# Attention, router and dispatch in one stage by groups of batches; expert rows weighted and added to DRAM by scatters

## The chip, the cores and the metric

The kernel runs on one core of a Trainium2 chip. The metric is the device time of one execution in microseconds. The core has five engines that run side by side, each with its own queue of instructions in order: TensorE (PE, with the weight load as PEld), VectorE (DVE), ScalarE (ACT), GpSimd (POOL) and SyncE (SP). They meet only at semaphores. SP and ACT issue plain DMAs; GpSimd issues the indirect ones. SBUF has 128 partitions, PSUM eight banks of 128 x 512 fp32.

## The reference

Inputs are x (8, 64, 256, 4) and token ids x_txt (8, 128). Two encoders give 256 and 128 rows of 256 numbers for each of 8 batches, together N = 3072 rows h. Then

```
h = concat([tok(x), txt(x_txt)], axis=1)           # (8, 384, 256)
h = h + attn(layernorm(h))                         # cumulative softmax attention
h = h + moe(layernorm(h))                          # this and the line above: the changed part

# attn, per row, u = layernorm(h)*gamma + beta
q, k, v = u@Wq + bq, u@Wk + bk, u@Wv + bv
pq = cumsum(softmax((q@Wqa + bqa)/16) * q) / (1..384)
mk = pq * k
pk = cumsum(softmax((mk@Wka + bka)/16) * mk) / (1..384)
attn = pk * v

# moe: 8 experts, the 2 best of each row, capacity 960 rows an expert
logits = xf @ w_g;  topv, topi = top_k(logits, 2);  probs = softmax over the two
rank of a row in its expert: all first choices in row order, then all second choices
rows with rank >= 960 are dropped
out = sum over kept choices of prob * (gelu(xf @ c_fc[e]) @ c_proj[e])
```

## The kernel before, in words

Rows stand in tiles of 128: three tiles a batch, 24 in all, kept in SBUF as hidden (Hs). The program is a row of phases, and between two phases all engines meet: tok_phase, txt_phase, attn_phase, router_phase, expert_phase.

attn_phase (L970) folds Wq and Wqa into one matrix (L1026 to L1039), then loops over 8 batches. Each engine has a written order. TensorE's body (L1099): transposes and projections of batch b+1 woven with the query sums, transposes, key logits and key sums of batch b. Each projection fills two banks, and VectorE adds the biases while it copies them out (add_biases, L1200, L1203 and L1204). VectorE also takes maxima, weighs, multiplies and norms; GpSimd only raises variances to -0.5 (L1020).

router_phase (L1266) norms all 24 tiles, transposes them (L1338), multiplies by the gate weights (L1344), and then VectorE picks the two best experts and computes slots for all 24 tiles at once in about forty small chained operations (L1385 to L1423). GpSimd then issues 48 indirect scatters (L1325), one for each choice and tile, which copy normed rows to their slots in the DRAM tensor dispatched. That tensor was cleared by four DMAs (L1313). VectorE makes the low half of expert 0's weights meanwhile (L1432).

expert_phase (L1435) takes 16 steps, two for each of 8 experts, with 480 rows a step in four blocks of 120 (TH = 4). In a step x_expert is loaded (L1484), transposed (L1533) and split into a high and a low part (L1617, L1620). The up product takes three passes (L1547), gelu on ScalarE (L1597) and its split (L1599, L1634) follow, then the down product (L1562), four row blocks that use two banks in turn. TensorE's order is up(n+1), columns(n+2), down(n). VectorE's is split_gelu(n+1), columns_out(n+2), rows_out(n). Each row block is copied out (L1610) and each step stored to expert_out (L1496). The weights of the next expert are split in pieces between (L1589, L1628).

The line that ties the down product to the copies, L1559, is this: before block t TensorE waits until block t-1 of the count has been copied, one block behind, so block 2 waits for the copy of block 0.

```
pe.wait_ge(g["ye_done"], START + n * TH + (t - 1))
```

After the last step GpSimd gathers, for each tile, the two expert rows of every token (48 gathers, L1522), VectorE multiplies each by its weight and adds it to hidden (L1649, L1651), and SP stores the tile (L1511).

Of the kernel before, what the change touches and what calls it, by code (L numbers as in the profile page):

```python
# [40 lines left out]
C_ALL = C_EOQ + 2  # L41
# [20 lines left out]
def program(nc, a, out):  # L62
    with ExitStack() as ctx:
# [19 lines left out]
        phases = [tok_phase, txt_phase, attn_phase, router_phase, expert_phase]  # L83
        s["xd"] = nc.dram_tensor("dispatched", [SLOTS + TOPK * N, D], F32, kind="Internal").ap()
        s["yd"] = nc.dram_tensor("expert_out", [SLOTS, D], F32, kind="Internal").ap()
        s["out_stats"] = sb("out_stats", [P, NT, 6])
        s["scatter_at"] = sb("scatter_at", [P, TOPK * NT], I32)
        s["gather_at"] = sb("gather_at", [P, TOPK * NT], I32)
        s["mix_weights"] = sb("mix_weights", [P, TOPK, NT])
# [37 lines left out]
        attn_mem, txt_mem, expert_mem = ExitStack(), ExitStack(), ExitStack()  # L127

        def shared(mem, *shape):
            return mem.enter_context(nc.sbuf_tensor(*shape))  # L130
        s["attn_w"] = dict(W=shared(attn_mem, "a_w", [P, DC, 4, D], F32), WKA=shared(attn_mem, "a_wka", [P, DC, D], F32), WQA=shared(attn_mem, "a_wqa", [P, DC, D], F32),
                           BI=shared(attn_mem, "a_bias", [P, 4, D], F32), BKA=shared(attn_mem, "a_bka", [P, D], F32), COL=shared(attn_mem, "a_cols", [P, 3, DC], F32))
        s["txt_w"] = [dict(qkv=shared(txt_mem, f"w_qkv{p}", [P, DC, 3, D], F32), wc=shared(txt_mem, f"w_c{p}", [P, DC, D], F32), w1=shared(txt_mem, f"w_1{p}", [P, DC, M], F32),
                           w2=shared(txt_mem, f"w_2{p}", [P, MC, D], F32), vec=shared(txt_mem, f"w_vec{p}", [P, 5, D], F32), b1=shared(txt_mem, f"w_b1{p}", [P, MC], F32)) for p in range(2)]
        for f, made in built:
            if f is attn_phase:
                txt_mem.close()
            if f is router_phase:
                attn_mem.close()
# [32 lines left out]
def load_attn(sp, s):  # L172
    a, done, w = s["a"], s["attn_phase"]["aw_load"], s["attn_w"]
    for i, n in ((0, "Wq"), (2, "Wk"), (3, "Wv")):
        sp.dma_start(w["W"][:, :, i, :], a["L0_attn_" + n].rearrange("(c p) n -> p c n", p=P)).then_inc(done, 16)
    sp.dma_start(w["WQA"][:], a["L0_attn_Wqa"].rearrange("(c p) n -> p c n", p=P)).then_inc(done, 16)
    sp.dma_start(w["WKA"][:], a["L0_attn_Wka"].rearrange("(c p) n -> p c n", p=P)).then_inc(done, 16)
    for i, n in enumerate(("bq", "bqa", "bk", "bv")):
        sp.dma_start(w["BI"][:, i, :], a["L0_attn_" + n].partition_broadcast(P)).then_inc(done, 16)
    sp.dma_start(w["BKA"][:], a["L0_attn_bka"].partition_broadcast(P)).then_inc(done, 16)  # L180
# [789 lines left out]
def attn_phase(s, made):  # L970
    sem = s["sem"]
    if made is None:
        names = ["aw_load", "wqT_tr", "wqT_done", "fold_mm", "aw_ready", "aw_rep", "avar_done", "arstd_done", "u_done", "gt_tr", "gt_done",
                 "aproj_done", "kv_done", "max1_done", "exp1_done", "wq_done", "cum1_done", "m_done", "t2_tr", "mt_done", "klog_done",
                 "kl_done", "max2_done", "exp2_done", "kw_done", "cum2_done", "attn_out", "attn_chain", "attn_waited"]
# [3 lines left out]
    tri, ones = s["tri"], s["ones"]  # L979
    W, WKA, WQA, BI, BKA, COL = (s["attn_w"][x] for x in ("W", "WKA", "WQA", "BI", "BKA", "COL"))  # L980
    WQT = sb("a_wqT", [P, DC, D])
    BQR = sb("a_bq_rep", [P, DC, P])
    U = sb("a_u", [P, 2, TPB, D])
    GT = sb("a_gT", [P, TPB, DC, P])
    QA = sb("a_qa", [P, 2, TPB, 2, D])
    KV = sb("a_kv", [P, 2, TPB, 2, D])
    WQ = sb("a_weighted_q", [P, TPB, D])
    Mx = sb("a_mixed", [P, TPB, D])
    MT = sb("a_mixedT", [P, TPB, DC, P])
    KL = sb("a_klog", [P, TPB, D])  # L990
    KW = sb("a_weighted_k", [P, TPB, D])
    TM = sb("a_tmp", [P, TPB, D])
    ST = sb("a_st", [P, TPB, 6])
    MV = sb("a_mv", [P, TPB, 2])
    VE = sb("a_ve", [P, TPB])
    RS = sb("a_rs", [P, TPB])
    NM = sb("a_negmax", [P, 2, TPB])
    SM = sb("a_sum", [P, 2, TPB])
    SCALE = float(D) ** -0.5

    def turn_bank(u, use):

        return (3, 5)[(u + use) % 2]

    def steps(eng, before, body):

        before()
        with eng.Fori(0, B // 2 - 1) as bp:
            for u in range(2):
                body(bp * 2 + u, u, None)  # L1010
        for b in (B - 2, B - 1):
            body(b, b % 2, b)

    blk = nc.Block()
    with blk:
        @blk.gpsimd
        def _(pool):
            with pool.Fori(0, B) as b:
                pool.wait_ge(g["avar_done"], START + b + 1)
                nc.gpsimd.tensor_tensor(out=RS[:], in0=VE[:], in1=K[:, C_NHALF:C_NHALF + 1].to_broadcast([P, TPB]), op=ALU.pow).then_inc(g["arstd_done"], 1)  # L1020

        @blk.tensor
        def _(pe):
            pe.wait_ge(g["aw_load"], START + 16 * 13)

# [13 lines left out]
            pe.wait_ge(g["aw_ready"], START + 4)  # L1039

            def rows_to_columns(b, u, j):
                n = b * TPB + j
                pe.wait_ge(g["u_done"], START + n + 1)
                pe.wait_ge(g["gt_done"], START + n)
                for c in range(DC):
                    last = nc.tensor.transpose(ps[:, 2, c * P:(c + 1) * P], U[:, u, j, c * P:(c + 1) * P], ident)
                last.then_inc(g["gt_tr"], 1)

            def project(b, j):
                n = b * TPB + j  # L1050
                pe.wait_ge(g["gt_done"], START + n + 1)

                pe.wait_ge(g["kv_done"], START + n - min(j, 1))
                for i in range(2):
                    for c in range(DC):
                        last = nc.tensor.matmul(ps[:, (6 if j == 1 else 0) + i, :], GT[:, j, c, :], W[:, c, 2 * i:2 * i + 2, :].rearrange("p i n -> p (i n)"), start=(c == 0), stop=(c == DC - 1))  # L1056
                last.then_inc(g["aproj_done"], 1)

            def running_sum(b, j, bank, src, ready):

                pe.wait_ge(g[ready], START + b * TPB + j + 1)
# [4 lines left out]
            def mixed_transpose(b, j):  # L1066
                n = b * TPB + j
                pe.wait_ge(g["m_done"], START + n + 1)
                pe.wait_ge(g["mt_done"], START + n)
                for c in range(DC):  # L1070
                    last = nc.tensor.transpose(ps[:, 4, c * P:(c + 1) * P], Mx[:, j, c * P:(c + 1) * P], ident)
                last.then_inc(g["t2_tr"], 1)

            def query_sum(b, u, j):

                if j < 2:
                    pe.wait_ge(g["attn_out"], START + b * TPB - 1 + j)
                else:
                    pe.wait_ge(g["m_done"], START + b * TPB + 1)
                running_sum(b, j, turn_bank(u, j), WQ, "wq_done").then_inc(g["cum1_done"], 1)  # L1080

            def key_logits(b, u, j):
                pe.wait_ge(g["mt_done"], START + b * TPB + j + 1)
                if j < 2:
                    pe.wait_ge(g["m_done"], START + b * TPB + j + 2)
                else:
                    pe.wait_ge(g["kl_done"], START + b * TPB + 1)
                for c in range(DC):
                    last = nc.tensor.matmul(ps[:, turn_bank(u, TPB + j), 0:D], MT[:, j, c, :], WKA[:, c, :], start=(c == 0), stop=(c == DC - 1))
                last.then_inc(g["klog_done"], 1)  # L1090

            def key_sum(b, u, j):
                if j < 2:
                    pe.wait_ge(g["kl_done"], START + b * TPB + j + 2)
                else:
                    pe.wait_ge(g["attn_out"], START + b * TPB + 1)
                running_sum(b, j, turn_bank(u, 2 * TPB + j), KW, "kw_done").then_inc(g["cum2_done"], 1)

            def body(b, u, fixed):  # L1099

                more = fixed is None or fixed < B - 1
                if more:
                    rows_to_columns(b + 1, 1 - u, 0)
                    rows_to_columns(b + 1, 1 - u, 1)
                    project(b + 1, 0)
                for j in range(TPB):
                    query_sum(b, u, j)
                if more:
                    rows_to_columns(b + 1, 1 - u, 2)
                for j in range(TPB):  # L1110
                    mixed_transpose(b, j)
                    if j == 0 and more:
                        project(b + 1, 1)
                for j in range(TPB):
                    key_logits(b, u, j)
                if more:
                    project(b + 1, 2)
                for j in range(TPB):
                    key_sum(b, u, j)

            def before():
                for j in range(TPB):
                    rows_to_columns(0, 0, j)
                for j in range(TPB):
                    project(0, j)

            steps(pe, before, body)
# [576 lines left out]
```

## Time and profile before

| | us |
|---|---|
| median of three runs | 1549.26 (1548.67 to 1550.08) |
| the profiled execution | 1550.27 |
| its span, first to last instruction | 1548.5 |
| TensorE busy | 1242.7 (80%) |
| VectorE busy | 823.0 (53%) |
| ScalarE busy | 481.0 (31%) |
| GpSimd busy | 187.0 (12%) |

The span is what the trace covers; everything below is told in microseconds from its start. A busy share is an average over phases that have different limits, so the phases have to be looked at one by one.

### The profile page before, as it was taken

What the parts mean: (1) busy time and instruction counts of PE and PEld (TensorE: products, weight loads), DVE (VectorE), ACT (ScalarE), POOL (GpSimd) and SP (SyncE); (2) the same over time, 40 slices, a digit from 0 to 9 for tenths busy, and PEclk for the clock granted to TensorE, in tenths of its full rate; (3) what the DMA queues carried; (4) which work ended last, traced back from release to release, by engine and by line L of the source; (5) the groups of instructions that cost most, each with busy time, mean ns of one, the idle gap of its engine ahead of it and who ended that gap; (6) DMA issues with size and microseconds to landing.
All of it is one profiled execution on the core that took longest, in us unless ns stands there. A gap on an engine that the chain in (4) does not pass through costs nothing. (4 is left out here: it accounts for less than half of the span.)

```text
span 1548.5 us, 19288 instructions
## 1 busy us (share of the span) xinstructions
PE 1242.7 (80%) x7115; PEld 900.5 (58%) x7115; DVE 823.0 (53%) x1853; ACT 481.0 (31%) x1063; POOL 187.0 (12%) x225
## 2 busy tenths in 40 slices
PE   5885789999999999998688887630399999999910
PEld 3663456565657575654445555520289999999910
DVE  2785455665747474755467776440154544554323
ACT  1110334334343424332122222220153553454300
POOL 2000000110101010101100000127200000000056
PEclk9886689999999999999899999555599999999965
DMA  3062000003000300000000000602233323332134
GB/s 89 21 204 52 1 1 1 1 1 100 1 1 11 90 1 1 1 1 0 1 1 0 0 0 1 258 21 102 79 93 98 101 66 106 93 85 74 27 109 148
DMA packets 58450, 78.91 MB, mean 51 GB/s; under 512 B 10752, under 2 KB 50816, under 8 KB 57856
## 3 DMA queue, kind: packets, MB, share of 16 engines
q1 hardware_dynamic: 51792, 63.83, 13.7%
q0 software_dynamic: 4992, 13.64, 2.9%
q8 instruction: 54, 0.88, 0.2%
q10 hardware_dynamic: 1584, 0.33, 0.1%
q14 instruction: 28, 0.23, 0.0%
HBM read 52.62 MB, written 25.17 MB: 50 GB/s over the span
## 5 line engine op out<-in xcount | busy, mean ns | idle before, releaser
L862 DVE TENSOR_REDUCE neg_max<-banks 128x8 f32<-128x1024 f32 x64 | 78.3, 1223 | 132.0 <-PE banks L565 132.0
L1562 PE MATMUL banks<-w_proj_hi,gelu_hi 128*120 128x256 f32 x512 | 144.2, 282 | 0.0
L1562 PE MATMUL banks<-w_proj_hi,gelu_lo 128*120 128x256 f32 x512 | 143.3, 280 | 0.0
L1562 PE MATMUL banks<-w_proj_lo,gelu_hi 128*120 128x256 f32 x512 | 142.9, 279 | 0.0
L1634 DVE TENSOR_TENSOR gelu_lo<-gelu_raw,gelu_hi 128x480 fp32r<-128x480 f32 x128 | 84.3, 659 | 89.9 <-ACT gelu_hi L1599 89.9
L623 PE MATMUL banks<-h1T,w 128*128 128x512 f32 x256 | 126.7, 626 | 0.5 <-ACT h1T L769 0.5
L1597 ACT ACTIVATE gelu_raw<-banks 128x480 f32<-128x480 f32 x128 | 71.5, 559 | 167.5 <-issue 159.8
L634 PE MATMUL banks<-w,ff1T 128*128 128x256 f32 x512 | 121.4, 384 | 0.8 <-ACT ff1T L775 0.8
L634 PEld LDWEIGHTS banks<-w,ff1T 128*128 128x128 f32 x512 | 94.5, 190 | 17.8 <-issue 4.6
L1547 PE MATMUL banks<-x_expertT_hi,w_fc_hi 128*128 128x480 f32 x256 | 98.4, 384 | 5.4 <-issue 5.4
L1547 PE MATMUL banks<-x_expertT_hi,w_fc_lo 128*128 128x480 f32 x256 | 98.8, 386 | 0.0
L1547 PE MATMUL banks<-x_expertT_lo,w_fc_hi 128*128 128x480 f32 x256 | 98.2, 384 | 0.0
L765 ACT ACTIVATE probsT<-banks 128x512 f32<-128x512 f32 x128 | 69.5, 595 | 88.1 <-PE banks L583 88.1
L1522 POOL DMA_INDIRECT w_raw<-expert_out,gather_at x48 | 45.7, 952 | 400.3 <-DMA expert_out<-y_rows 385.9
L1562 PEld LDWEIGHTS banks<-w_proj_lo,gelu_hi 128*120 128x120 f32 x512 | 93.1, 182 | 0.0
L1562 PEld LDWEIGHTS banks<-w_proj_hi,gelu_lo 128*120 128x120 f32 x512 | 93.0, 182 | 0.0
L1562 PEld LDWEIGHTS banks<-w_proj_hi,gelu_hi 128*120 128x120 f32 x512 | 92.8, 181 | 0.0
L579 PE MATMUL banks<-qT_masked,kT 32*128 32x256 f32 x512 | 84.7, 421 | 9.7 <-ACT shiftT L757 9.7
L565 PE MATMUL banks<-kT_masked,qT 32*128 32x256 f32 x512 | 77.4, 422 | 13.2 <-ACT qT_masked L750 13.2
L1056 PE MATMUL banks<-a_w,a_gT 128*128 128x512 f32 x192 | 87.9, 603 | 0.0
L1533 PE MATMUL banks<-consts,x_expert 120*128 120x120 f32 x128 | 16.6, 275 | 81.3 <-DMA x_expert<-dispatched 81.3
L1610 DVE COPY y_rows<-banks 120x256 f32<-120x256 f32 x64 | 27.0, 423 | 99.4 <-PE banks L1562 99.4
(216 smaller groups left out, 2369.5 us busy)
## 6 DMA issues: line engine op xcount, KB each, us to landing
w<-in_L_txt_W SPq DMA_DIRECT2D x8, 1024.0 KB, 8.3
w_raw<-in_L_ffn_c_fc SPq DMA_DIRECT2D x8, 1024.0 KB, 6.7
w_raw<-in_L_ffn_c_proj SPq DMA_DIRECT2D x8, 1024.0 KB, 7.0
dispatched<-zeros SPq DMA_DIRECT2D x4, 1920.0 KB, 13.4
x_expert<-dispatched SPq DMA_DIRECT2D x16, 480.0 KB, 4.6
expert_out<-y_rows SPq DMA_DIRECT2D x16, 480.0 KB, 3.6
out<-hidden SPq DMA_DIRECT2D x24, 128.0 KB, 1.9
tok_x<-in_x SPq DMA_DIRECT2D x8, 256.0 KB, 3.4
```

Of the source, the lines that this page charges most:

```text
L565: last = nc.tensor.matmul(ps[:, BA + x, c * 256:(c + 1) * 256], QT[r:r + 32, c, j * P:(j + 1) * P], K2[r:r + 32, c, j, :, :].rearrange("p ...
L579: nc.tensor.matmul(ps[:, BB + x, c * 256:(c + 1) * 256], KT[r:r + 32, c, j * P:(j + 1) * P], Q2[r:r + 32, c, j, :, :].rearrange("p e l -> ...
L623: last = nc.tensor.matmul(ps[:, BD[m % 2], :], w_of(t)["w1"][:, c, m * P:(m + 1) * P], h1T[:, c, :], start=(c == 0), stop=(c == DC - 1))
L634: last = nc.tensor.matmul(ps[:, BD[j % 2], 0:D], F1T[:, m, j * P:(j + 1) * P], w_of(t)["w2"][:, m, :], start=(m == 0), stop=(m == MC - 1))
L765: nc.scalar.activation(PR[:, n % 2, x, :], ps[:, BB + x, :], ACT.Exp).then_inc(g["exp_done"], 1)
L862: ch.link(nc.vector.tensor_reduce(out=NM[:], in_=ps[:, BA:BA + 2, :].rearrange("p b (i l) -> p (b i) l", i=4), op=ALU.max, axis=AX.X, nega ...
L1056: last = nc.tensor.matmul(ps[:, (6 if j == 1 else 0) + i, :], GT[:, j, c, :], W[:, c, 2 * i:2 * i + 2, :].rearrange("p i n -> p (i n)"), s ...
L1522: pool.indirect_dma_start(out=GA[:, i % R, k, :], out_offset=None, in_=s["yd"], in_offset=bass.IndirectOffsetOnAxis(ap=GI[:, k * NT + i:k ...
L1547: last = nc.tensor.matmul(ps[:, FCB[m % 4], 0:HALF], FC[e % 2][x][:, c, m * P:(m + 1) * P], XT[y][:, h, c, :], start=((c, x, y) == (0, 0, ...
L1562: last = nc.tensor.matmul(ps[0:CT, 5 + t % 2, 0:D], GH[x][:, h, m, t * CT:(t + 1) * CT], PJ[e % 2][y][:, m, :], start=((m, x, y) == (0, 0, ...
L1597: nc.scalar.activation(G4[:, m % 4, :], ps[:, FCB[m % 4], 0:HALF], ACT.Gelu).then_inc(g["gelu_done"], 1)
L1634: nc.vector.tensor_tensor(out=GH[1][:, n % 2, m, :], in0=G4[:, m % 4, :], in1=GH[0][:, n % 2, m, :].bitcast(F32), op=ALU.subtract).then_in ...
```

## The change

Four phases instead of five: attn_phase and router_phase become mid_phase. What it does, part by part:

- *Attention.* The biases are no longer added by VectorE. The three bias vectors are cut into three bf16 parts on three partitions once (BR, BP, ROWS), and TensorE adds them with one K=3 product in front of each projection and each key-logit product. Maxima, exponentials and weighing read PSUM directly; ScalarE copies keys and values out and scales them by 1/position (kv_out); ScalarE also norms the rows (normed, x_rows).
- *Router.* Batch b-1 is normed, transposed and multiplied by the gate weights inside iteration b of the attention loop. Picks, weights and slots run for a group of batches: (0,1), (2,3), (4,5), (6), (7), in the iteration after the group's last batch. First choices fill an expert's slots from the front, second choices from the back.
- *Dispatch.* GpSimd scatters a group as soon as its slots are known. A row now carries four more numbers: its token's index, its first expert and both weights (ROW = 260). Hidden rows are also stored to a DRAM tensor, acc.
- *Experts.* meta(n) reads the extra columns of a step's rows: index and weight. rows_out multiplies each row by its weight. GpSimd adds every block of 120 rows to acc with an accumulating scatter, each behind the landing of the one before.
- *End.* The gathers and adds go. acc is copied to out by four DMAs, two from SP's and two from ACT's queue, once all 64 adds have landed.

The core of the diff:

```
+GROUPS = ((0, 1), (2, 3), (4, 5), (6,), (7,))
+ROW = D + 4
 # TensorE, project(n) and key_logits(n)
+    nc.tensor.matmul(ps[:, bank, :], onesB[0:3, :], ROWS[:, i * 2 * D:(i + 1) * 2 * D], start=True, stop=False)
...
+    nc.tensor.matmul(ps[:, bank, 0:D], onesB[0:3, :], ROWS[:, 4 * D:5 * D], start=True, stop=False)
 # TensorE, iteration b of the merged stage
+    u_columns(n1); u_columns(n1 + 1); project(n1)
+    query_sum x3; x_columns(batch b-1) x3; u_columns(n1 + 2)
+    mixed_columns(n0); project(n1 + 1); mixed_columns(n0 + 1); mixed_columns(n0 + 2)
+    gate_logits(b - 1); key_logits x3; project(n1 + 2); key_sum x3; ranks(group of b - 1)
 # VectorE, iteration b
+    row_max1(n0 + 2); weigh_q(n0 + 2); row_max1(n1); shift3(b - 1); mix x3; weigh_q(n1); stats1(b + 2)
+    row_max1(n1 + 1); row_max2 x3; weigh_q(n1 + 1); weigh_k x3; weight_lo(b); picks(group of b - 1)
+    shift1(b + 2); add_out x3; add_rows x3; stats3(b); weights, slots(group of b - 1)
 # GpSimd
+    pool.wait_ge(g["xd_zeroed"], START + 64)
+    for b in range(B):
+        if b + 2 < B: rstd1(b + 2)
+        if b in (3, 5, 7): scatter((b - 3) // 2, 0, its tiles)
+        if b in (4, 6): scatter((b - 4) // 2, 1, its tiles)
+        rstd3(b)
+    scatter(2, 1); then for groups 3 and 4: both choices
 # in scatter(i, k): a group's first choices wait for every earlier second choice
+    if k == 0 and n0 > 0: pool.wait_ge(g["sw_second"], 16 * n0)
 # expert_phase, VectorE
-    dve.wait_ge(g[f"y_stored{h}"], START + 16 * (n // 2))
+    if n >= 2: dve.wait_ge(g["sw_added"], 16 * TH * (n - 1))
-    nc.vector.tensor_copy(YO[:, h, t, :], ps[0:CT, 5 + t % 2, 0:D])
+    nc.vector.tensor_scalar(out=YO[:, h, t, :], in0=ps[0:CT, 5 + t % 2, 0:D], scalar1=WT[:, h, 2, t:t + 1], ...)
+def meta(n):
+    if n >= 2: dve.wait_ge(g["sw_added"], 16 * TH * (n - 1))
+    two scalar_tensor_tensor, a copy and an add on (120, 4): weight and token index
 # expert_phase, VectorE's loop
     for n in range(STEPS):
         split_gelu(n + 1); columns_out(n + 2); rows_out(n)
+        meta(n + 2)
 # expert_phase, GpSimd
+    for n in range(STEPS):
+        for t in range(TH):
+            i = n * TH + t
+            pool.wait_ge(g["ye_done"], START + i + 1)
+            if i > 0: pool.wait_ge(g["sw_added"], 16 * i)
+            pool.indirect_dma_start(out=s["acc"], out_offset=(TI[:, n % 2, t:t + 1]), in_=YO[:, n % 2, t, :],
+                                    compute_op=ALU.add).then_inc(g["sw_added"], 16)
 # the end, SP (i = 0, 1) and ACT (i = 2, 3)
+    wait_ge(g["sw_added"], 16 * STEPS * TH)
+    dma_start(out[i * (N // 4):(i + 1) * (N // 4), :], s["acc"][i * (N // 4):(i + 1) * (N // 4), :])
```

## Rows read from the trace of the kernel before

**Rows 1.** Table by stretch: us, length, busy us (x instructions) per engine, clock, DMA.
```profile
785.40:956.05 170.65, 142.10 (x505) 86.02 (x503) 127.45 (x335) 47.15 (x147) 5.10 (x6) 1.00 0.00 0
956.05:974.30 18.25, 11.35 (x42) 8.17 (x42) 12.05 (x34) 4.54 (x15) 0.00 (x0) 0.91 0.00 0
974.30:1035.00 60.70, 35.48 (x148) 29.66 (x148) 26.97 (x92) 19.03 (x51) 7.40 (x2) 0.51 0.42 165
1035.00:1103.30 68.30, 0.00 (x0) 0.00 (x0) 4.57 (x3) 0.00 (x0) 48.11 (x48) 0.50 0.27 92
1141.50:1478.65 337.15, 337.13 (x2312) 315.98 (x2310) 163.78 (x286) 151.24 (x279) 0.00 (x0) 1.00 0.29 81
1478.65:1548.50 69.85, 0.00 (x0) 0.00 (x0) 23.69 (x49) 0.00 (x0) 45.68 (x48) 0.54 0.47 142
```

**Rows 2.** The chain that ended last: start us, us, what.
```profile
1445.73 10.46 PE banks L1547 x48
1456.19 22.46 PE banks L1562 x192
...
1542.52 2.78 DMA w_raw<-expert_out,gather_at
```

**Rows 3.** Timeline of the dispatch: start us, us, engine, line, operation.
```profile
1036.40 1.83 POOL L1325 DMA_INDIRECT dispatched<-x_norm,scatter_at  x1 [0.30 <-issue]
1037.32 2.28 DVE L1432 TENSOR_TENSOR w_proj_lo<-w_raw,w_proj_hi 128x2048 fp32r<-128x2048 f32 x1
...
1096.54 0.96 POOL L1325 DMA_INDIRECT dispatched<-x_norm,scatter_at  x1 [0.30 <-issue]
1103.35 7.15 SPq L1484 DMA_DIRECT2D x_expert<-dispatched  x3
```

**Rows 4.** Timeline of the attention prologue.
```profile
764.86 0.42 DVE L1182 TENSOR_SCALAR a_wka<-a_wka 128x512 f32<-128x512 f32 x1
```

**Rows 5.** Groups of instructions by line, 785.4 to 956.05 us.
```profile
L1203 DVE TENSOR_TENSOR a_qa<-banks,a_bias 128x512 f32<-128x512 f32 x22 | 15.1, 686 | 9.8 <-PE banks L1056 9.8
```

**Rows 6.** Timeline of TensorE in the first attention batch.
```profile
787.15 3.60 PE L1056 MATMUL banks<-a_w,a_gT 128*128 128x512 f32 x8
790.58 0.59 PE L1064 MATMUL banks<-a_weighted_q,consts 128*128 128x256 f32 x2
...
801.60 1.10 PE L1089 MATMUL banks<-a_wka,a_mixedT 128*128 128x256 f32 x4 [1.33 <-DVE a_klog L1239]
```

**Rows 7.** Timeline of the router: gate products, then two of the slot operations.
```profile
986.37 3.42 PE L1344 MATMUL banks<-w_gate,r_rowsT 128*128 128x8 f32 x16
...
1033.29 0.21 DVE L1420 TENSOR_TENSOR slots_scatter<-slots_scatter,consts 128x48 f32<-128x48 f32 x1
1033.54 0.21 DVE L1421 TENSOR_TENSOR slots_scatter<-slots_scatter,slots 128x48 f32<-128x48 f32 x1
```

**Rows 8.** DMA issues: count, KB each, median us from issue to landing.
```profile
w_raw<-in_L_ffn_c_proj SPq DMA_DIRECT2D x8, 1024.0 KB, 7.0
...
dispatched<-x_norm,scatter_at POOLq DMA_INDIRECT x48, 2.4
w_raw<-expert_out,gather_at POOLq DMA_INDIRECT x48, 2.8
```

**Rows 9.** Timeline of VectorE in one expert step.
```profile
1300.56 0.69 DVE L1628 TENSOR_TENSOR w_proj_lo<-w_raw,w_proj_hi 128x512 fp32r<-128x512 f32 x1
1301.16 1.22 DVE L1617 CAST x_expertT_hi<-banks 128x480 fp32r<-128x480 f32 x2
...
1303.42 0.41 DVE L1610 COPY y_rows<-banks 120x256 f32<-120x256 f32 x1
1304.86 0.42 DVE L1610 COPY y_rows<-banks 120x256 f32<-120x256 f32 x1 [1.02 <-PE banks L1562]
1307.69 0.42 DVE L1610 COPY y_rows<-banks 120x256 f32<-120x256 f32 x1 [2.40 <-PE banks L1562]
```

**Rows 10.** Line L1313, the four DMAs that clear dispatched.
```profile
DMA to landing us min/median/max: 6.0/13.4/19.9
```

More of the change, by code:

```diff
@@ L997, in attn_phase @@
+    RS = sb("a_rs", [P, 2, TPB])
+    SH = sb("a_shift", [P, 2, TPB])
+    ST3 = sb("r_st", [P, TPB, 6])
+    MV3 = sb("r_mv", [P, TPB, 2])
+    VE3 = sb("r_ve", [P, TPB])
+    RS3 = sb("r_rs", [P, TPB])
+    SH3 = sb("r_shift", [P, TPB])
     NM = sb("a_negmax", [P, 2, TPB])
     SM = sb("a_sum", [P, 2, TPB])
[L999 to L1012, printed above, removed]
+    RC = sb("a_recip", [P, 2, TPB])
@@ new lines, in mid_phase, with group_of @@
+    W1P = sb("gap_plus", [P, NG])
+    TOT = sb("first_totals", [P, E])
+    RK = sb("rank", [P, NG, TOPK, E])
+    AT = sb("slot_at", [P, NG, TOPK, E])
+    KO = sb("kept_onehot", [P, NG, TOPK, E])
+    KEPT = sb("kept", [P, NG, TOPK])
+    SL = sb("slots", [P, NG, TOPK])
+    SI = sb("scatter_at", [P, NT, TOPK], I32)
+    B_QA, B_KV, B_TR, B_SUM, B_R = (0, 1), 2, (3, 6), (4, 5), 7
+    R_RANK, R_TOT = 256, 256 + NG * TOPK * E
+    def group_of(b):
+        return next(i for i, x in enumerate(GROUPS) if x[-1] == b) if any(x[-1] == b for x in GROUPS) else None
@@ L1022, in _ @@
+            scatter(2, 1, range(tiles_before(2), tiles_before(3)))
+            for i in (3, 4):
+                for k in range(TOPK):
+                    scatter(i, k, range(tiles_before(i), tiles_before(i + 1)))
+            pool.wait_ge(g["sw_first"], 16 * NT)
+            pool.wait_ge(g["sw_second"], 16 * NT)
         @blk.tensor
@@ L1051, in project @@
                 pe.wait_ge(g["gt_done"], START + n + 1)
-                pe.wait_ge(g["kv_done"], START + n - min(j, 1))
-                for i in range(2):
-                    for c in range(DC):
[L1056 to L1061, printed above, removed]
+                pe.wait_ge(g["wq_done"], START + n - 1)
@@ L1121, in before, with gate_logits @@
[L1121 to L1127, printed above, removed]
+                    last = nc.tensor.transpose(ps[:, x_bank(n), c * P:(c + 1) * P], X3[:, n, c * P:(c + 1) * P], ident)
+                last.then_inc(g["x_tr"], 1)
+            def gate_logits(b):
+                if b == 0:
+                    pe.wait_ge(g["wg_load"], START + 16)
+                done = sum(1 for x in GROUPS if x[-1] < b)
+                pe.wait_ge(g["ranks_read"], START + done)
+                for j in range(TPB):
+                    n = TPB * b + j
+                    pe.wait_ge(g["rt_done"], START + n + 1)
+                    for c in range(DC):
+                        last = nc.tensor.matmul(ps[:, B_R, n * E:(n + 1) * E], XT[:, j, c, :], WG[:, c, :], start=(c == 0), stop=(c == DC - 1))
+                last.then_inc(g["logit_mm"], 1)
@@ new lines, in stats3 @@
+            def stats3(b):
+                for j in range(TPB):
+                    dve.wait_ge(g["attn_out"], START + TPB * b + j + 1)
+                    last = nc.vector.bn_stats(ST3[:, j, :], Hst(Hs, TPB * b + j))
+                ch.link(last)
+                if b >= 1:
+                    dve.wait_ge(g["x_done"], START + TPB * b)
+                dve.sem_inc(g["mid_waited"], 1)
+                for j in range(TPB):
+                    last = nc.vector.bn_aggr(MV3[:, j, :], ST3[:, j, :])
+                ch.link(last)
+                nc.vector.tensor_scalar(out=VE3[:], in0=MV3[:, :, 1], scalar1=EPS, scalar2=None, op0=ALU.add).then_inc(g["var3_done"], 1)
```

883 lines of the change are left out of this document (520 added, 363 removed).

## The prediction

> **What bounds the kernel now.** I read the table by stage first, then the chain that ended last, then the timeline at the seams. The stages are: eight attention batches (785.4 to 974.3 us, behind a prologue), router (to 1035), dispatch (to 1103.3), experts (to 1478.65), gather and mix (to 1548.5) [rows 1]. The reader is to see three kinds. In the batches TensorE is busy 142 of 171 us and one batch takes (956.05 - 785.4) / 7 = 24.4 us. In the expert stage TensorE is busy all of 337 us: 22.5 us a step, sixteen steps. In the router, the dispatch and the last 69.85 us TensorE does little or nothing. The chain names what those last 69.85 us hold: behind the two last down products (22.46 us) come 48 gathers with their adds and stores, of which the last lands 2.78 us from the start of its issue [rows 2]. The dispatch is 48 scatters 1.27 us apart on GpSimd's queue (1035.05 to 1096.54), and x_expert is asked for at 1103.35 [rows 3].
>
> So from the last attention batch to x_expert 129 us pass (974.3 to 1103.35), and 70 us behind the experts. The change attacks both, and puts a new serial queue beside the experts.
>
> **1. The bias rows (prologue).** Before the first transpose VectorE makes the bias rows on three partitions: about ten operations over up to 1280 elements. 512 elements took 0.42 us in one-input form and 0.69 us from PSUM with two inputs [rows 4, 5], so 0.8 to 1.0 and 1.4 us for 1280: 11 us, with nothing beside them. The norms of batches 0 and 1 move under the folding, which returns about 4. With three K=3 products more, batch 0 starts its iteration at 792 instead of 785.4 us: +6.5.
>
> **2. A batch.** TensorE's work now: 24 records for the projections, 3.45 us for eight (787.15 to 790.6), 36 records of 256 columns at 0.215, 12 transposes at 0.107: 10.3 + 7.7 + 1.3 = 19.3 of 24.4 us; the rest is stalls such as the 1.33 us in front of the second key logits [rows 6]. Added: six transposes 0.6; twelve gate records, 0.21 each at the low clock [rows 7], about 1.8; the bias products 1.6. That makes 23.3 even without a stall. I went through the new order by hand and keep 2.1 us of stalls: 1.0 from transpose to column copy, 0.7 because three row transposes share two banks, 0.4 at the third key logits. So 25.4 us a batch, 22.2 for batch 0, which has no previous batch to route. VectorE loses two adds of 0.69 us a tile [rows 5] and more; ScalarE, busy 47 of 171 us [rows 1], takes the copies for nothing. Bounds: 23.3 and 28.
>
> **3. Picks and slots.** They run on VectorE once a group: 24 small operations before add_out, 14 behind stats3, each about 0.23 us from start to start (the slot operations of now: 0.21 each, 0.25 apart) [rows 7]. That is 5.5 and 3.5 us in order ahead of work that TensorE waits for: key_sum of the third tile waits for the first add_out (3.7 us late), the next third query sum for its weigh_q (3 us). Groups 0, 1, 2 cost 6.7 + 6.7 + 3.7 = 17 us up to the start of batch 7's iteration. Batch 7's starts at 792 + 22.2 + 6 x 25.4 + 17 = 984, and its last key sum ends 25 us later, at 1009 (17 us as now, 1 for the gate products, 6 for picks and slots).
>
> **4. What is left of router and dispatch.** 30 of the 48 scatters are issued beside batches 3 to 7 or wait for the end; 18 come behind attention: the second choices of group 2, then groups 3 and 4. GpSimd gets to them 4.9 us behind the last key sum. Six issues of 1.27 us, the landing (2.4 us from the start of an issue [rows 8]), six, a landing, six, a landing: 26.4; then the 4.4 us that lie between the last landing and the request for x_expert now (1096.54 + 2.4 to 1103.35) [rows 3]. 1009 + 35.7 = 1044.6 against 1103.35: **-58.7 us**. The logits and slots of batch 7 are ready 22 us behind the last key sum, just in time. Clearing dispatched (four DMAs, the last landed within 19.9 us [rows 10]) moves under the prologue, where only the reciprocal roots of batch 2, due at 814, wait for it. The 24 new stores of hidden rows to DRAM, 128 KB each, stand in SP's queue, which holds nothing else that is due; the last one's landing, about 2 us, lies under the 18 scatters.
>
> At 1036.40 a scatter's issue took 1.83 us instead of 0.96 while VectorE ran a two-input subtraction of 2.28 us [rows 3]; I add nothing, as an iteration of 25 us hides six issues at either price. [...]
>
> **5. Experts: a new wait.** Each step issues four accumulating scatters, each behind the landing of the one before: 64 in series, each t us. meta(n+2), which stands in VectorE's queue directly behind rows_out(n), waits until *all four of step n* have landed. Queued behind it on VectorE: the eight splits, four weight pieces, four column copies, then rows_out(n+1), whose first row block frees the bank that the third block of down(n+1) needs. From the release: meta 0.85 (four operations of 0.21 [rows 7]), splits and pieces 12 x 0.6 (1300.56 to 1301.16), columns 2.26 (to 1303.42), row block 0.42: 10.7 us [rows 9]. A down product takes 11.23 us, an up product 10.46 [rows 2], transposes 0.8; the row blocks are 2.83 us apart [rows 9]. Unhindered, the first block is therefore out 7.8 us before the end of down(n), so the chain ends 4t - 7.8 behind it; the third block of down(n+1) wants its bank 10.46 + 0.8 + 5.6 = 16.9 behind it. No stall up to 4t - 7.8 + 10.7 = 16.9, t = 3.5. Once TensorE is held up, a chain starts as soon as that 10.7 is over and the step becomes 4t + 10.7 (22.5 needs t = 3.0).
>
> What t is no row shows: no DMA adds to DRAM now. From below: a plain scatter lands 2.4 us from its start; from above, a scatter and a gather one after the other, 2.4 + 2.8 = 5.2 [rows 8]. I take 3.2: the scatter, the 0.4 by which a gather from DRAM is slower, 0.3 for bytes read a second time (48 scatters kept the DMA engines busy 0.27 of 68.3 us, 0.38 us each for reading and writing [rows 1]) and 0.1 for the wait. That lies between the two regimes, and a 1 MB weight load, 7 us to landing [rows 8], lies beside the first scatter of each chain: I price 1 us for each of the 14 steps: **+14 us**. Both ends: 0 at 2.9, 56 at t = 4.0, and at 5.2 it is 56 x 5.2 - 168 = 123.
>
> The Trainium skill says in "Collectives: The Full Stack", section "The bandwidth ceiling: the fold count and why AG ≠ RS ≠ AR", that a DMA add is not slow for its arithmetic but because it reads two sources; no run here shows it yet. By it the 0.38 us of bytes would grow to at most 0.76 and t to 3.3.
>
> **6. The end.** The gathers, adds and stores (69.85 us [rows 1]) go. What is late next: the chain of step 14 runs into that of 15, so the last scatter lands 8t - 19 = 6.6 us behind the last product; then 3.1 MB from DRAM to DRAM in four DMAs on two queues. The clearing wrote 7.9 MB in 20 us [rows 10]: 8 us for 3.1 MB, twice that if reading the DRAM shares the rate; 13 taken, and 1.4 for issue and end. 21 against 69.85: **-48.8**. Bounds 15 and 35.
>
> **Sum.** 1548.5 - 58.7 + 14 - 48.8 = 1455 of span. The profiled execution took 1550.27, 1.8 over its span and 1.0 over the median of the three runs, 1549.26; so 1456.
>
> **Rivals.**
> - *Adds to DRAM are as cheap as scatters* (t under 2.9): no stall, tail 18: 1548.5 - 58.7 - 52 = 1438. For it: the bytes are a sixth of a landing. Against: the add must read DRAM first.
> - *The add chain holds TensorE up moderately* (t 3.5 to 4.3): 56t - 168 of stalls and 8t - 17 of tail make the span 1249 + 64t, 1493 at 3.8. For it: the weight loads on the same engines, the wait after each landing.
> - *The other side:* meta's wait with a dear add. The same line reaches 1548.5 at t = 4.68 and decides from there; at 5.2 the time is 1583, slower than before. For it: every add waits for the whole round trip of the one before, and VectorE stands still meanwhile. Against: two full landings in series would be needed.
> - *The merged stage is no shorter per batch:* 28 us in place of 25.4 and 10 more for groups: 1456 + 18 + 10 = 1484. VectorE's queue is in strict order and now carries the routing too.
>
> **Chances.** Forecast 0.38, cheap add 0.18, moderate hold-up 0.24, long batches 0.10, dear add 0.10. The range 1430 to 1520 leaves out the dear add and half of the extremes; the likeliest case alone has 1440 to 1475. A measurement here tells 0.2% (3 us) from no change. Faster 0.89, same 0.02, slower 0.09.
>
> **What would show it.** Step 5: the landing of the adding scatters, and the period of a step: 22.5, or 4t + 10.7 with an idle gap of TensorE in front of the third row block. Step 4: first x_expert request near 1045. Steps 2, 3: 25.4 us from batch to batch, 3 to 4 us gaps in the iterations with picks. Step 6: about 21 us behind the last product. A t above 4.6, or a batch above 30 us, makes the forecast wrong.

## The result, and the profile after

The changed kernel takes 1681.1 us (1679.9 to 1681.6, four runs) against 1549.6 of the kernel before (1548.7 to 1550.1, four runs): 1.085 times as long, 95% interval 1.084 to 1.086. The forecast was 1456, with a range of 1430 to 1520. The profiled execution has a span of 1679.3 us against 1548.5.

By stretch, after (us, busy time of PE, PEld, DVE, ACT, POOL with the number of instructions, granted clock, DMA share, GB/s), the rows are the attention batches 0 to 7 up to the last key sum, the tail of the dispatch up to the request for x_expert, the experts up to the last product, and the end.

```profile
796.60:1038.60 242.00, 208.90 (x750) 117.90 (x750) 119.72 (x452) 93.24 (x253) 40.37 (x43) 0.93 0.09 30
1038.60:1075.30 36.70, 4.56 (x25) 3.71 (x21) 11.07 (x61) 2.82 (x7) 18.24 (x19) 0.50 0.21 76
1075.30:1647.40 572.10, 396.71 (x2432) 360.89 (x2432) 188.36 (x375) 172.33 (x313) 94.94 (x60) 0.83 0.26 53
1647.40:1679.30 31.90, 0.00 (x0) 0.00 (x0) 0.48 (x1) 0.00 (x0) 6.32 (x4) 0.56 0.42 115
```

The batches run from 796.60 instead of 785.40 us, and beside [rows 1, 3] the account closes. x_expert is requested at 1075.3 instead of 1103.35: -28.0. From there to the last product 572.1 us pass instead of 375.3: +196.8. The end takes 31.9 instead of 69.85: -38.0. The sum is +130.8, the difference of the spans. Two of the three parts got shorter, as intended, and the third took back both and more.

What that third part waits for stands in the chain of work that ended last, here in one step of the experts (start us, us, what):

```profile
1196.89 0.40 DVE shared L1796
1197.29 0.29 issue
1197.58 3.79 DMA mixed_rows<-shared,token_of
...
1201.41 0.74 issue
1202.15 3.74 DMA mixed_rows<-shared,token_of
...
1206.68 3.79 DMA mixed_rows<-shared,token_of
...
1211.26 3.75 DMA mixed_rows<-shared,token_of
1215.01 0.02 issue
1215.04 0.17 DVE weight_of L1804
...
1215.63 0.32 SPq L1672
1215.95 0.05 issue
1216.00 7.23 DMA w_raw<-in_L_ffn_c_proj
...
1223.25 0.02 ACT w_proj_hi L1770
...
1235.04 0.40 DVE shared L1796
1235.44 0.29 issue
1235.73 3.58 DMA mixed_rows<-shared,token_of
```

Here DVE shared L1796 is a row block times its weight, mixed_rows is acc, to which the scatters add, weight_of L1804 is the first operation of meta, and SPq L1672 is the load of a step's rows. Read it as a loop: 1197.58 to 1235.73 is one step, 38.15 us where TensorE's own work is 22.5. Four adds one after the other take 17.4 us, 4.55 apart; meta and the row load's issue 1.0; a weight load 7.2; then 12.5 us of ScalarE and VectorE (gelu, pieces, columns) up to the row block that starts the next four. The weight load stands in the chain because of a wait on SP that the change also adds, in front of a queue in which the weights stand behind the rows. meta_done counts the finished calls of meta:

```
 def rows_in(n):
     if n >= 2:
         sp.wait_ge(g["xe_tr"], START + 2 * n - 2)
+        sp.wait_ge(g["meta_done"], START + n - 1)
```

The two ends of it are in ScalarE's timeline of the same step, and then in TensorE's group on the page (line, out<-in, shapes, count | busy us, mean ns | idle before, releaser):

```profile
1206.51 0.61 ACT L1780 ACTIVATE gelu_hi<-gelu_raw 128x480 fp32r<-128x480 f32 x1
1223.25 0.63 ACT L1770 ACTIVATE w_proj_hi<-w_raw 128x512 fp32r<-128x512 f32 x1 [16.13 <-DMA w_raw<-in_L_ffn_c_proj]
```

```profile
L1728 PE MATMUL banks<-x_expertT_hi,w_fc_hi 128*128 128x480 f32 x256 | 110.4, 431 | 162.7 <-ACT gelu_raw L1778 157.3
```

TensorE's 162.7 idle us are put down to gelu; but gelu waits behind the conversion, the conversion for the DMA, the DMA for meta, and meta for the adds. The chain shows this order, the group does not.

The same load and the same conversion in one step of the kernel before:

```profile
1186.93 0.47 SPq L1492 DMA_DIRECT2D w_raw<-in_L_ffn_c_proj  x1
1201.55 0.62 ACT L1589 ACTIVATE w_proj_hi<-w_raw 128x512 fp32r<-128x512 f32 x1
```

There the load has 14.6 us before ScalarE asks for it, and no wait stands at the conversion. In the changed kernel it has 7.25 (1216.00 to 1223.25), which is the load itself.

### The profile page after: what moved, and what is told of

It reads as the page before. It is cut to its first block and busy times, and to the rows that moved or that the text cites. A ratio compares the mean times of both kernels' runs of the same rounds, so it can differ in the third digit from the quotient of the medians.

```text
span 1679.3 us, 19303 instructions
## 1 busy us (share of the span) xinstructions
PE 1302.3 (78%) x7198; PEld 919.0 (55%) x7198; DVE 778.6 (46%) x1935; ACT 512.4 (31%) x1121; POOL 243.8 (15%) x248
## 3 DMA queue, kind: packets, MB, share of 16 engines
q0 software_dynamic: 11904, 15.31, 5.5%
## 5 line engine op out<-in xcount | busy, mean ns | idle before, releaser
L1728 PE MATMUL banks<-x_expertT_hi,w_fc_hi 128*128 128x480 f32 x256 | 110.4, 431 | 162.7 <-ACT gelu_raw L1778 157.3
L1703 POOL DMA_INDIRECT mixed_rows<-shared,token_of x64 | 101.3, 1582 | 494.4 <-DVE shared L1796 357.7
L1728 PEld LDWEIGHTS banks<-x_expertT_hi,w_fc_hi 128*128 128x128 f32 x256 | 55.1, 215 | 176.4 <-ACT gelu_raw L1778 162.2
L1728 PE MATMUL banks<-x_expertT_lo,w_fc_hi 128*128 128x480 f32 x256 | 107.7, 421 | 0.0
L1728 PE MATMUL banks<-x_expertT_hi,w_fc_lo 128*128 128x480 f32 x256 | 107.3, 419 | 0.0
L1179 PE MATMUL banks<-shared,a_gT 128*128 128x512 f32 x192 | 101.4, 653 | 0.0
L1780 ACT ACTIVATE gelu_hi<-gelu_raw 128x480 fp32r<-128x480 f32 x128 | 77.4, 605 | 4.1
## 6 DMA issues: line engine op xcount, KB each, us to landing
dispatched<-zero_rows SPq DMA_DIRECT2D x4, 1950.0 KB, 12.5
```

What stands on the lines that cost most here:

```text
L1179: last = nc.tensor.matmul(ps[:, bank, :], GT[:, j, c, :], W[:, c, 2 * i:2 * i + 2, :].rearrange("p i n -> p (i n)"), start=False, stop=(c ...
L1703: pool.indirect_dma_start(out=s["acc"], out_offset=bass.IndirectOffsetOnAxis(ap=TI[:, n % 2, t:t + 1], axis=0), in_=YO[:, n % 2, t, :], in ...
L1728: last = nc.tensor.matmul(ps[:, FCB[m % 4], 0:HALF], FC[e % 2][x][:, c, m * P:(m + 1) * P], XT[y][:, h, c, :], start=((c, x, y) == (0, 0, ...
L1780: nc.scalar.activation(GH[0][:, h, m, :], G4[:, m % 4, :], ACT.Copy).then_inc(g["g_hi"], 1)
```

## The experiments

**Four buffers for token and weight.** meta no longer waits for the adds of two steps before.

```
-TI = sb("token_of", [CT, 2, TH], I32);  WT = sb("weight_of", [CT, 2, 3, TH])
+TI = sb("token_of", [CT, 4, TH], I32);  WT = sb("weight_of", [CT, 4, 3, TH])
 # meta(n); every index n % 2 of the two tensors becomes n % 4
-    if n >= 2: dve.wait_ge(g["sw_added"], 16 * TH * (n - 1))
+    if n >= 4: dve.wait_ge(g["sw_added"], 16 * TH * (n - 3))
```

> The change's kernel with token_of and weight_of in four buffers instead of two, so that meta(n) waits only for the adds of step n-4 and no longer for those of step n-2; nothing else is touched (rows_out keeps its own wait for the adds of step n-2). Theory A (the 38.1 us step is an order of waits: the four adds, then meta, then SP's row load, then the 7 us weight load that stands behind it, then the first conversion of ScalarE): with meta released early the load starts early and the row blocks wait for adds that were issued a step before; the adds need 4 x 4.55 = 18.2 us of a step of 22.5, so the step falls to 22.5 to 24 us, x_expert to last product takes 365 to 385 us instead of 572, and the time is 1475 to 1500. Theory B (adds, weight loads and the lower clock are slow beside each other, whatever waits for what): the step stays over 30 us and the time over 1560. Theory A', only the adds' own wait matters and not the weight load behind it: the step is 4t + 10.7 = 29 today and would fall by no more than 6 us, time above 1580.

Measured: 1546.2 us, ratio 0.997 (0.996 to 0.999), a step of 27.5 us. Theory B is out, and so is A', but the time lies 46 us above the range of A. SP and ScalarE in this kernel:

```profile
1295.87 0.32 SPq L1672 DMA_DIRECT2D shared<-dispatched  x1
1296.24 0.54 SPq L1680 DMA_DIRECT2D w_raw<-in_L_ffn_c_proj  x1
1303.91 0.63 ACT L1770 ACTIVATE w_proj_hi<-w_raw 128x512 fp32r<-128x512 f32 x1 [5.22 <-DMA w_raw<-in_L_ffn_c_proj]
```

meta(n) waits for no add now, but it still stands behind rows_out(n-2) in VectorE's queue, so rows and weights are asked for only when the down product is over. ScalarE reaches the conversion two gelus into the up product, and the load needs 7.7 us (1296.24 to 1303.91): 5.2 us of stall a step, about the difference between 27.5 and 22.5.

**Weights ahead of rows in SP's queue.**

```
 for n in range(STEPS):
-    rows_in(n)
     if n % 2 == 1 and 1 <= (n - 1) // 2 < E: weights_raw((n - 1) // 2, 0)
     if n % 2 == 0 and 1 <= (n - 2) // 2 < E: weights_raw((n - 2) // 2, 1)
+    rows_in(n)
```

> The change's kernel with one order turned round: SP issues the raw weights of step n before the expert rows of step n, so that a 1 MB weight load no longer stands in SP's queue behind the wait for meta. All waits are as they were. Theory A: the 7 us load and its surroundings leave the chain that each step runs through, the four adds and meta stay in it; the step goes from 38.1 to about 4t + 10.7 = 29 us, fourteen steps give back some 127 us, and the time is about 1555 (1540 to 1580). Theory B, the load is in the chain only because it is slow beside the adds: the step stays at 36 to 38 us, time above 1650.

Measured: 1562.0 us, ratio 1.008 (1.005 to 1.011), a step of 28.3. The chain of this kernel has no weight load left in it:

```profile
1192.13 0.17 DVE weight_of L1804
...
1201.89 0.40 DVE shared L1796
...
1202.58 3.72 DMA mixed_rows<-shared,token_of
...
1216.23 3.90 DMA mixed_rows<-shared,token_of
1220.12 0.02 issue
1220.15 0.17 DVE weight_of L1804
```

17.5 us of adds, and 10.5 from meta (1192.13) to the first add, where the forecast had 10.7. Theory A holds: swapping the issue order of two DMAs is worth 119 us.

**Both edits.**

> Both edits of the first two runs in one kernel: token_of and weight_of in four buffers, and the raw weights ahead of the expert rows in SP's queue. Ring alone gave a step of 27.5 us, in which ScalarE stood 5.2 us before the first conversion for the weight load that is issued only behind meta; weights first alone gave 28.3 us, near 4 x 4.55 + 10.7 = 28.9. Theory A (one chain of waits, cut by either edit in another place): together nothing waits longer than TensorE's own 22.5 us, and the adds need 18.2 of them; fifteen steps at 22.5 to 23, time 1463 to 1480. Rival (a floor of another kind near 27.5 us, such as adds, loads and row loads beside each other): the step stays at 27 us, time about 1540.

Measured: 1483.7 us, ratio 0.958 (0.956 to 0.960). SP asks for rows every 22.5 us (1262.15, 1284.64, 1307.17), and the stretch of the experts is as long as before the change, with TensorE at 0.98 of its clock instead of 0.83:

```profile
1076.40:1453.00 376.60, 365.16 (x2432) 339.70 (x2432) 190.46 (x376) 171.39 (x313) 101.12 (x61) 0.98 0.40 81
```

The rival floor does not exist. The total is 4 us above my range. Sixteen steps of 22.5 are 360 of the 376.6 us, and behind the last product another 29.2 pass, in which the last adds still run in series. In ScalarE's queue the conversions, which in eleven steps of the changed kernel (1139 to 1558) waited 176 us for weight loads, wait for none here (1127 to 1400). The square of the four runs, 1681.1, 1546.2, 1562.0, 1483.7: either edit takes 119 to 135 us, both 197. They cut one chain, so the gains don't add.

**The addition left out, first alone, then with the weights first.** The scatters write instead of adding; the output then lacks the sum.

```
-    in_=YO[:, n % 2, t, :], in_offset=None, compute_op=ALU.add)
+    in_=YO[:, n % 2, t, :], in_offset=None)
```

> The change's kernel with the scatters of expert rows writing instead of adding (the sum of a token's two expert rows and the residual is thereby left out; the same 64 scatters go one after the other to the same rows). It prices the addition by itself. If the addition is what makes t 4.55 us, t falls to the 2.4 us landing of a plain scatter plus the 0.75 us of waking up, 3.15, and the step from 38.1 to 38.1 - 4 x 1.4 = 32.5 us: time about 1600. If the length of t is the serial round trip and not the addition, t stays above 4.2 and the time above 1665. If VectorE's work or the weight load on the queues makes it, the same: no change.

> Weights first, and the scatters of expert rows writing instead of adding (the sum is left out). Two buffers as in the change's kernel, so meta still waits for the step's four scatters. It tests the formula step = 4t + 10.7 at another t. With t = 3.15 (984 ns of issue, landing 2.4, wake-up 0.75) the step is 23.3 us against 28.3 with t = 4.55; time about 1562 - 14 x 5.1 - 5 = 1485. Rival (the weight load and the row load hold the step, not t): above 26 us, time above 1525.

Measured: 1611.4 us and 1489.1 us. GpSimd, adding (the changed kernel) and then not adding (the first of these):

```profile
1202.15 1.57 POOL L1703 DMA_INDIRECT mixed_rows<-shared,token_of  x1 [2.98 <-DMA mixed_rows<-shared,token_of]
1206.68 1.59 POOL L1703 DMA_INDIRECT mixed_rows<-shared,token_of  x1 [2.96 <-DMA mixed_rows<-shared,token_of]
```

```profile
1226.32 0.98 POOL L1703 DMA_INDIRECT mixed_rows<-shared,token_of  x1 [2.46 <-DMA mixed_rows<-shared,token_of]
1229.77 0.98 POOL L1703 DMA_INDIRECT mixed_rows<-shared,token_of  x1 [2.46 <-DVE shared L1796]
```

t is 4.55 with the addition and 3.44 without. Of the 1.1 between them 0.6 lies in the issue (1.58 against 0.98) and 0.5 in what follows up to the landing (3.8 against 2.65 from the start of the issue). So most of t is the round trip of any serial scatter; my expectation of 3.15 was 0.3 short. The step falls from 38.1 to 33.8, about four times 1.1. With the weights first it is 23.8 against 4 x 3.44 + 10.7 = 24.5, and 28.3 against 28.9 with the addition: the formula holds at both values of t, 0.6 to 0.7 high. Without the addition the links are no longer held by the landing alone: a row block ended 32 of GpSimd's 64 waits in the first of these kernels and 19 in the changed one, 16 of them in each at the start of a step. So 3.44 is read from links like the first line, and TensorE's row blocks come at nearly the same pace in that kernel.

**Bias products left out** (projections and key logits lack their biases).

```
-nc.tensor.matmul(ps[:, bank, :], onesB[0:3, :], ROWS[:, i * 2 * D:(i + 1) * 2 * D], start=True, stop=False)
-nc.tensor.matmul(ps[:, bank, 0:D], onesB[0:3, :], ROWS[:, 4 * D:5 * D], start=True, stop=False)
```

> The change's kernel without the bias products (three rows deep) on TensorE in the attention batches: projections and key logits then lack their biases; the making of the bias rows stays. It tells how much of the 27.4 us of a batch without picks (forecast 25.4) they are. Theory A (0.31 us of their own and 0.2 for the change of kind of product: about 0.5 us in each of six projection halves and 0.4 in each of three key logits): 4.2 us a batch, so 23.2 to 24 us a batch without picks, and x_expert asked for 30 us earlier, at about 1045; time about 1650. Theory B (TensorE waits for VectorE's queue in any case, and the bias products fill the wait): 25.5 to 27 us a batch and x_expert at 1060 to 1072, time 1666 to 1678.

Measured: 1657.8 us; x_expert at 1052.2 instead of 1075.3; a batch without picks takes 23.9 us (816.54 to 840.48) instead of 27.4. So leaving the bias products out gives 3.4 of the 27.4 us. I had expected 4.2, and 30 us in all where it was 23. The third key logits then wait 0.3 us for ScalarE, where the bias products had covered that. In the three batches with picks the gap at the third key sum grew from 3.6 to 4.6 us, and in all three the four records behind it ran at the low clock (2.05, 1.98 and 2.04 us), in the changed kernel in one (1.10, 2.04 and 1.10 us). The first of these batches got only 0.9 us shorter. TensorE in the changed kernel:

```profile
844.83 0.39 PE L1177 MATMUL banks<-a_bias_rows,ones_bf 3*128 3x512 bf16 x1
845.14 1.98 PE L1179 MATMUL banks<-shared,a_gT 128*128 128x512 f32 x4
847.06 0.38 PE L1177 MATMUL banks<-a_bias_rows,ones_bf 3*128 3x512 bf16 x1
```

A K=3 product holds TensorE 0.31 us, and the four fp32 records behind it take 1.92 from start to start, where eight took 3.43 before [rows 6]: 0.5 us for each half projection, not the 0.2 that I had put in the sum.

**The first six scatters of the tail earlier**, with both edits.

```
                 rstd1(b + 2)
...
+                if b == 7:
+                    scatter(2, 1, range(tiles_before(2), tiles_before(3)))
                 rstd3(b)
-            scatter(2, 1, range(tiles_before(2), tiles_before(3)))
```

> As the kernel with both edits, and GpSimd issues the six scatters of group 2's second choices before the reciprocal root of batch 7's hidden rows (it stands still from 1019 to 1042 us in the change's kernel, and these scatters need nothing of batch 7). If the three rounds of six scatters with their landings are what x_expert waits for, 9.6 us, x_expert is asked for 8 to 10 us earlier and the time is that much under the kernel with both edits: 1455 to 1470. Rival (the slots of groups 3 and 4 are ready just in time and hold x_expert instead; slots of group 4 came at 1056): only 0 to 3 us come back.

Measured: 1479.3 us, ratio 0.954 (0.953 to 0.956); x_expert at 1071.0 instead of 1076.4. 5.5 us came back, not 8 to 10: GpSimd then waits for the slots of group 4, as the rival had it in part.

```profile
1051.88 0.96 POOL L1113 DMA_INDIRECT dispatched<-x_norm,scatter_at  x1 [0.30 <-issue]
1057.67 0.96 POOL L1113 DMA_INDIRECT dispatched<-x_norm,scatter_at  x1 [4.83 <-DVE scatter_at L1544]
```

**The picks behind the first add_out**, with both edits.

```
 # VectorE, iteration b
-picks(group of b - 1); shift1(b + 2); add_out x3
+shift1(b + 2); add_out(n0); picks(group of b - 1); add_out(n0 + 1); add_out(n0 + 2)
```

> As the kernel with both edits, and the picks of a group stand behind the first add_out of the batch in VectorE's queue instead of ahead of it. TensorE's third key_sum waited 3.62 us for that add in each batch with picks. Theory (the order in VectorE's queue makes the gap): the 3.6 us gap goes in the batches with picks, x_expert is asked for 7 to 11 us earlier. Rival (the picks only move: the later adds, the statistics and the slots come 5.4 us later, and the next query_sum waits for them instead): the 1.8 us gap at the next query_sum grows to 5 us and nothing comes back.

Measured: 1480.9 us; x_expert 2.7 us earlier, of which 2.1 are there already at the start of batch 0 (795.47 instead of 797.55). A batch with picks takes 31.1 instead of 31.3 us, and the one behind it 30.1 instead of 29.4. The theory is wrong, and so is its rival. TensorE before and after the edit (the changed kernel, then this one):

```profile
881.64 1.10 PE L1186 MATMUL banks<-a_weighted_k,consts 128*128 128x256 f32 x4 [3.62 <-DVE a_tmp L1464]
892.05 1.10 PE L1186 MATMUL banks<-a_weighted_q,consts 128*128 128x256 f32 x4 [1.79 <-DVE a_mixed L1448]
```

```profile
881.61 0.22 PE L1260 MATMUL banks<-onehot_bf,stri_bf 128*128 128x96 bf16 x1 [3.41 <-DVE earlier_counts_bf L1511]
```

The gap left the key_sum and went to the rank products, four records later in TensorE's queue, which need the picks themselves.

**Routing spread over the queues**, with all of the above.

```
 # TensorE, iteration b, groups 0 to 2
 u_columns(n1); u_columns(n1 + 1); project(n1)
+ranks(group of b - 2)
 ...
-ranks(group of b - 1)
 # VectorE, iteration b, groups 0 to 2
 mix x3; weigh_q(n1)
+weights, slots(group of b - 2)
 ...
-weights, slots(group of b - 1)
```

> The kernel with four buffers, weights first and the early six scatters, and the routing of groups 0, 1 and 2 spread over VectorE's and TensorE's queues: the picks stand behind the first add_out, the three rank products stand one projection later in TensorE's queue (in the run with the picks alone moved they waited 3.4 us for the picks, where the key_sum had waited before, and the batch stayed 31 us), and the fourteen slot operations stand behind the third mix and the next weigh_q of the following batch instead of ahead of its first query sums. Theory (both gaps of a batch with picks are the order of two queues, 3.6 at the key_sum or the ranks and 1.8 to 3 at the query sum): batches with picks fall from 31.3 by 3 to 5 us each, three of them and the one of batch 6 in part; x_expert asked for at 1058 to 1064 instead of 1071, time 1466 to 1473. Rival (VectorE's 9 us of routing are simply too much for a batch of 27 us, wherever they stand): the gaps turn up behind another product, and x_expert comes within 3 us of 1071.

Measured: 1471.3 us, ratio 0.949 (0.948 to 0.951); x_expert at 1064.7, 6.3 us earlier, just short of its expected range; the time lies inside its own. A batch with picks still takes 30.6, and the one behind it 30.7, so a pair takes 61.3 us where it took 60.8. What came back did not come from these batches, but from batch 7: from its first query sum to the end of its last key sum 24.5 us pass (1006.67 to 1031.2) where the kernel with the early scatters took 31.9 (1007.62 to 1039.5): its third query sum waits 2.2 us instead of 5.3, and its third key sum no longer waits 4.9. TensorE and ScalarE in the first batch with picks:

```profile
882.86 0.98 PE L1168 MATMUL banks<-consts,a_u 128*128 128x128 f32 x4 [3.09 <-ACT a_u L1313]
```

```profile
881.53 0.21 ACT L1361 ACTIVATE gap<-gap 128x6 f32<-128x6 f32 x1 [7.75 <-DVE gap L1508]
```

The gap at the query sums of the batches behind went; the 3 us now came through a third queue: ScalarE's exponential of the gap waits for the picks, and the norms behind it feed TensorE's transposes.

**ScalarE's exponential behind the norms**, on top.

```
-gate_exp(group of b - 1); kv_out(n1 + 2); normed(b + 2)
+kv_out(n1 + 2); normed(b + 2); gate_exp(group of b - 1)
```

> The last kernel, and ScalarE's exponential of the gap between the two picks stands behind the third copy of projections and the norms of batch b+2 instead of ahead of them. In the last run ScalarE stood 7.75 us before it, for the gap that VectorE's picks make, and TensorE 3.1 us before the next u_columns for the norms that stood behind it in ScalarE's queue: the same 3 us that had been at the key_sum and then at the ranks. Theory (the third queue in order): that gap goes, the batches with picks fall from 30.6 to 27.5 to 28 us, x_expert is asked for 5 to 8 us earlier, at 1057 to 1060, time 1463 to 1467. Rival (a fourth place takes it): x_expert within 2 us of 1064.7, time 1469 to 1472.

Measured: 1465.6 us, ratio 0.946 (0.944 to 0.947); x_expert at 1059.1, 5.6 us earlier. The batch with picks takes 27.4 us (851.89 to 879.26), like one without; the one behind it 30.8, with a 2.3 us wait in front of its first projection, so the routing still costs about 3 us a group where it had cost 6. The wait stands there for the same reason, one place further in ScalarE's queue: the column copies a_gT stand behind the exponential, which still waits for the picks.

```profile
881.18 0.21 ACT L1361 ACTIVATE gap<-gap 128x6 f32<-128x6 f32 x1 [2.16 <-DVE gap L1508]
```

So the rival, a fourth place, holds in part. This kernel is the fastest of all, 83 us under the kernel before.

Running the four adds of a step beside each other was not tried: two of them may meet in one of the spare rows of the accumulator, and no run here shows what two adds under way to one row leave there.

## Why the prediction was wrong

- **Step 5, the experts, is the step that failed**: 14 us forecast, 196.8 measured. It had two errors, told apart by the runs. (a) *A queue that the sum did not look at.* The step named what stands behind meta on VectorE, and not who else waits for it. SP's row load does, the 1 MB weight load stands behind that, and ScalarE's conversion waits for the load in the middle of its gelus. With the load moved ahead, 119 us come back. Before the change the load left right behind the columns' transposes, 14.6 us before its conversion, and its 7 us [rows 8] were covered. (b) *t*, taken as 3.2 and measured as 4.55, inside the bounds of 2.4 and 5.2. The step's own line, 56t - 168, gives 87 us for it (fourteen times 4t + 10.7 - 22.5 is rather 56t - 165, 90 us); the run that has only this part left lies 78 us above the one with neither. The structure, four adds plus 10.7 us, was right. I had started from the landing of one scatter, 2.4 us from its start, and put the wait behind it at 0.1. GpSimd took 0.75 from the landing to the next issue, the landing without addition came at 2.65, and such a link measured 3.44, more than the 3.2 that I had for one with the addition. The addition itself is 1.1, and I had 0.7 for it.
- The page named in that part of the prediction, the Trainium skill's "Collectives: The Full Stack", section "The bandwidth ceiling: the fold count and why AG ≠ RS ≠ AR", says that an add costs by reading two sources. The estimate by it was at most 3.3; the measured addition is 1.1 us a link, and more than half of it is GpSimd's issue, which no byte count gives.
- **The rivals.** The dear add was to decide from t = 4.68. At 4.55 its line gives 1540 of span; with x_expert 30.7 us late on top, 1571, and the run without the weight load in the chain had a span of 1559.6. So t and the late x_expert together already undo the gain, and the other 119 us are the weight load, which no rival held.
- **Step 6, the end**: 21 forecast, 31.9 measured. The last add was to land 8t - 19 behind the last product; with 4.55 that is 17.4, and it was 19.8. The copy of 3.1 MB took 12.0 with its issue (1667.27 to the end), against 14.4. The mechanism was right. With the measured t the sum would have been 31.8, but that it meets the 31.9 is luck: two errors of 2.4 us cancel.
- **Step 1**: VectorE's bias rows took 10.2 us (767.56 to 777.74) against 11. Batch 0's iteration started at 796.6, not 792. TensorE's first transpose is 8.3 us later than before (777.84 against 769.54), so of the 4 us that were to come back only about 2 did. From there to batch 0's iteration 18.7 us pass instead of 15.9, with six bias products in them, where the step counted three. The granted clock was low in both (0.76 over the first 13 us, 0.71 before the change), so it does not explain the 2.8 us.
- **Step 2, the batch**: 25.4 forecast, 27.4 measured (824.42 to 851.78). Bias products were put at 1.6, with no row behind that number, and are 3.4 us; that is nearly the 2 us. Without them it is 23.9 against 23.8 in my sum. That the rest meets to 0.1 is in part luck: the twelve gate records take 1.3 us, not 1.8, and the waits with the restarts behind them about as much more. Batch 0 took 27.9 against 22.2: 2 of it again the bias products, and its first eight projection records took 3.78 and 2.77 us a half instead of 1.98 each, at a granted clock of 0.88 over the batch; the sum had it at full clock.
- **Step 3, picks and slots**: the two stalls came where they were put and about as long: 3.6 at the third key sum (forecast 3.7) and 1.8 at the third query sum (forecast 3). Batch 7's iteration took 32 us against 25: behind two routed groups in a row the query sum waited 5.3 and the key sum 4.9, and the clock over it was 0.71. The last key sum ended at 1038.6 against 1009.
- **Step 4, the tail**: 36.7 us from the last key sum to the request, 35.7 forecast. The 30.7 us by which x_expert came later than 1044.6 are 4.6 of start, 5.7 of batch 0, 12.5 of batches 1 to 6, 7 of batch 7 and 1 of tail.
- That the clearing of dispatched and the stores of hidden rows cost nothing was right: neither stands in the chain. The slow issue of 1.83 us [rows 3] did not come back either: all 48 issues took 0.95 to 1.06 us.

## What to carry to other kernels

When a change adds a wait, follow it through every engine that waits for the waiting instruction, DMA issuers first: a load that stands behind it in a queue in strict order inherits the wait, and here that was worth more than the wait itself (119 us against 78). A chain of DMAs that wait for each other costs a link the landing, counted from the start of its issue, and the wake-up of the issuing engine behind it, not the landing alone; if a step has four links, ask at once how many buffers let the chain run a step behind. And a gap that moves when its instruction is moved belongs to the producer: look for its other consumers in all queues before moving the next thing.

## What the hardware showed that I had not expected

An accumulating scatter of 120 rows of 1 KB occupied GpSimd for 1.58 us against 0.98 for the same scatter without addition, and landed 3.8 us from its start. The addition also doubled the packets of GpSimd's DMA queue (11904 against 5760, for the same 15.31 MB), whose share of the 16 DMA engines' time was 5.5% of 1679.3 us against 3.2% of 1608.5. GpSimd took 0.74 to 0.76 us from the landing to the start of the next issue in nearly every link. A bf16 product of three rows in front of fp32 products cost 0.3 us of its own and 0.1 to 0.2 in the four records behind it. DRAM to DRAM, 3.1 MB in four DMAs on two queues landed within 12 us of the first issue.
